# The scan stage's feed-forward by chunks of 512 tokens, with one PSUM bank for gate and one for up

### What is the reference?

```python
def _L0_ffn_ref(x, lut, gate_idx, up_idx, down_idx):
    gate = x @ lut[gate_idx].T
    up = x @ lut[up_idx].T
    h = jax.nn.silu(gate) * up
    return h @ lut[down_idx].T
...
def step(state, inp):                      # in _L1_xattn_ref
    d, b, c, u = inp
    dA = jnp.exp(d[..., None] * A)
    state = state * dA + (d * u)[..., None] * b[:, None, :]
    y = jnp.einsum('bdn,bn->bd', state, c)
    return (state, y)
...
x = x + _L0_xattn_ref(_layernorm(x), fside_BxS2xS2_0, ctx_1024)
x = x + _L0_ffn_ref(_layernorm(x), ...)
x = x + _L1_xattn_ref(ctx_1024, _layernorm(x), ...)   # y = (y + D*u) * silu(z)
x = x + _L1_ffn_ref(_layernorm(x), ...)
```

### What does the change do?

A chunk is computed over all 512 tokens at once: 12 matmuls of 512 columns into the gate bank, then 12 into the up bank. At most one chunk stands in a slot (`CHUNKS_AT`), the down halves have a table for each batch (`DOWNS_AT`), and no down half is left after slot 63. Tanh, gate product and hidden product have 512 columns each; the gate product stands behind the first scan of a slot and the hidden product behind the second. The transposes of rows and of z go through the two banks of `G` instead of the four of `Dp`, so they are spread over slots; the normalisation of a batch's rows moves to the end of the batch before. `HBUF` is 6 chunks instead of 8 halves, and `hf` and `wdn` swap places in memory. The diff, cut to its core:

```diff
-UPS_IN = {3: 2, 4: 2, 5: 2, 6: 1, 7: 2, 8: 1, 9: 2, 10: 2, 11: 1, 12: 2, 13: 2, 14: 2, 15: 1}
-DOWNS_IN = {6: 1, 7: 2, 8: 2, 9: 2, 10: 2, 11: 2, 12: 1, 13: 2, 14: 2, 15: 2, 16: 2, 17: 2}
+CHUNKS_AT = ((3, 4, 5, 6, 7, 8, 9, 10, 11, 12, 13),) + (NB - 1) * ((2, 3, 4, 5, 7, 8, 9, 10, 11, 12, 13),)
+DOWNS_AT = ({4: 1, 5: 1, 6: 1, 7: 2, 8: 1, 9: 2, 10: 1, 11: 2, 12: 1, 13: 1, 14: 3, 15: 3, 16: 3},
+            {3: 1, 4: 1, 5: 1, 6: 2, 7: 2, 8: 2, 9: 1, 10: 1, 11: 1, 12: 1, 13: 1, 14: 3, 15: 3, 16: 2},
+            {3: 1, 4: 1, 5: 1, 6: 2, 7: 2, 8: 2, 9: 1, 10: 1, 11: 1, 12: 1, 13: 1, 14: 3, 15: 3, 16: 2},
+            {3: 1, 4: 1, 5: 1, 6: 2, 7: 2, 8: 2, 9: 1, 10: 2, 11: 1, 12: 2, 13: 1, 14: 3, 15: 3})
 Z_SLOT = 6
 UPW = 2 * D
 UPBUF = 2
 DNBUF = 3
 STBUF = 3
-HBUF = 8
+HBUF = 6
...
-def halves_of_slot(g):
+def chunks_of_slot(g):
 
     b, l = divmod(g, UNITS)
-    return counted(UPS_IN, b, l) if 0 <= b < NB else []
+    return [CH * b + CHUNKS_AT[b].index(l)] if 0 <= b < NB and l in CHUNKS_AT[b] else []
+
+
+def chunks_before(g):
+
+    return sum(len(chunks_of_slot(i)) for i in range(g))
 
 
 def downs_of_slot(g):
 
+    def counted(b, l):
+        done = sum(n for slot, n in DOWNS_AT[b].items() if slot < l)
+        return [HALVES * b + done + k for k in range(DOWNS_AT[b].get(l, 0))]
+
     b, l = divmod(g, UNITS)
-    late = counted(DOWNS_IN, b - 1, l + UNITS) if b > 0 else []
-    return late + (counted(DOWNS_IN, b, l) if b < NB else [])
+    late = counted(b - 1, l + UNITS) if b > 0 else []
+    return late + (counted(b, l) if b < NB else [])
...
-        th = sb("th", [P, 2, HALF], F32)
+        th = sb("th", [P, 2, S], F32)
...
-        wdn = sb("wdn", [P, DNBUF, D], F32)
+        hf = sb("hf", [P, HBUF, S], F32)
...
-        G = ctx.enter_context(nc.psum_tensor("mix_G", [P, 2, 2, HALF], F32))
+        G = ctx.enter_context(nc.psum_tensor("mix_G", [P, 2, S], F32))
         Dp = ctx.enter_context(nc.psum_tensor("mix_Dp", [P, TT, S], F32))
         YY = ctx.enter_context(nc.psum_tensor("mix_YY", [P, 2, S], F32))
         dA = YY[:, 0, :]
         Y = YY[:, 1, :].rearrange("p (t n) -> p t n", t=TT)
-        T = G[:, :, :, :].rearrange("p q v n -> p q (v n)")
+        T = G
...
-            def rows_transposes(b):
+            def rows_transposes(b, c):
                 pe.wait_ge(norm_ready[0], TT * b + TT)
-                if b > 0:
-                    pe.wait_ge(x2_ready, b)
+                if b > 0 and c < 2:
+                    pe.wait_ge(h_ready, HALVES * b)
+                if b >= EARLY and c == 0:
+                    pe.wait_ge(rT_copied, TT * (b - 1))
+                if b >= EARLY and c == 1:
+                    pe.wait_ge(shifted, b - 1)
+                if c > 1:
+                    pe.wait_ge(lo_ready, DC * b + c - 1)
+                for t in range(TT):
+                    last = nc.tensor.transpose(T[:, c % 2, t * P:(t + 1) * P], xn[:, t, c * P:(c + 1) * P], ident[:, :])
+                last.then_inc(xT_ready, 1)
+
+            def z_transposes(b, t):
+                if t == 0:
+                    pe.wait_ge(zz_ready, TT * b + TT)
+                if t < 2:
+                    pe.wait_ge(h_ready, 2 * chunks_before(UNITS * (b + 1) + Z_SLOT) - 1 + t)
+                else:
+                    pe.wait_ge(yz_ready, TT * b + t - 1)
+                at = slice(t * P, (t + 1) * P)
                 for c in range(DC):
-                    for t in range(TT):
-                        last = nc.tensor.transpose(Dp[:, c, t * P:(t + 1) * P], xn[:, t, c * P:(c + 1) * P], ident[:, :])
-                    last.then_inc(xT_ready, 1)
-
-            def z_transposes(b):
-                pe.wait_ge(zz_ready, TT * b + TT)
-                if b + 1 < NB:
-                    pe.wait_ge(lo_ready, b + 2)
-                for t in range(TT):
-                    for c in range(DC):
-                        at = slice(t * P, (t + 1) * P)
-                        nc.tensor.matmul(Dp[:, t, c * P:(c + 1) * P], xn[:, c, at], ident[:, :],
-                                         is_transpose=True, start=(c == 0), stop=False)
-                        last = nc.tensor.matmul(Dp[:, t, c * P:(c + 1) * P], xt[:, b % 2, c, at], ident[:, :],
-                                                is_transpose=True, start=False, stop=(c == DC - 1))
-                    last.then_inc(zT_ready, 1)
-
-            def up(i):
-                b, h = divmod(i, HALVES)
-                j, half = CH * b + h // 2, h % 2
-                if h == 0:
+                    nc.tensor.matmul(T[:, t % 2, c * P:(c + 1) * P], xn[:, c, at], ident[:, :],
+                                     is_transpose=True, start=(c == 0), stop=False)
+                    last = nc.tensor.matmul(T[:, t % 2, c * P:(c + 1) * P], xt[:, b % 2, c, at], ident[:, :],
+                                            is_transpose=True, start=False, stop=(c == DC - 1))
+                last.then_inc(zT_ready, 1)
+
+            def up(j, v):
+                b = j // CH
+                if j % CH == 0 and v == 0:
                     pe.wait_ge(hi_ready, DC * b + DC)
-                    pe.wait_ge(lo_ready, b + 1)
-                pe.wait_ge(up_in[j % UPBUF], 16 * (j // UPBUF) + 16)
-                if i > 1:
-                    pe.wait_ge(h_ready, i - 1)
-                if h == 0 and b >= NB - EARLY:
-                    pe.wait_ge(rT_copied, TT * (b - 1))
-                if h == 1 and b >= NB - EARLY:
-                    pe.wait_ge(rank_read, b - 1)
-                cols = slice(half * HALF, (half + 1) * HALF)
-                for v in range(2):
-                    steps = [(c, x, part) for c in range(DC) for x, part in ((xThi, 0), (xTlo, 0), (xThi, 1))]
-                    for n, (c, x, part) in enumerate(steps):
-                        last = nc.tensor.matmul(G[:, i % 2, v, :], wup[:, j % UPBUF, part, v * D + c * P:v * D + (c + 1) * P],
-                                                x[:, c, cols], start=(n == 0), stop=(n == len(steps) - 1))
+                    pe.wait_ge(lo_ready, DC * b + DC)
+                if v == 0:
+                    pe.wait_ge(up_in[j % UPBUF], 16 * (j // UPBUF) + 16)
+                if j > 0:
+                    pe.wait_ge(h_ready, 2 * (j - 1) + v + 1)
+                if b > 0 and j == chunks_before(UNITS * b + Z_SLOT):
+                    pe.wait_ge(yz_ready, TT * b - 1 + v)
+                steps = [(c, x, part) for c in range(DC) for x, part in ((xThi, 0), (xTlo, 0), (xThi, 1))]
+                for n, (c, x, part) in enumerate(steps):
+                    last = nc.tensor.matmul(G[:, v, :], wup[:, j % UPBUF, part, v * D + c * P:v * D + (c + 1) * P],
+                                            x[:, c, :], start=(n == 0), stop=(n == len(steps) - 1))
                 last.then_inc(gu_ready, 1)
 
             def down(i):
...
                 j, half = CH * b + h // 2, h % 2
                 rows = P if h // 2 < CH - 1 else LAST
                 pe.wait_ge(dn_in[j % DNBUF], 16 * (j // DNBUF) + 16)
-                pe.wait_ge(h_ready, i + 1)
+                pe.wait_ge(h_ready, 2 * j + 2)
                 if h == 0 and b > 0:
-                    pe.wait_ge(yz_ready, b)
+                    pe.wait_ge(x2_ready, b)
+                if h == 1 and b >= EARLY:
+                    pe.wait_ge(rank_read, b - 1)
                 for t in range(HT):
-                    last = nc.tensor.matmul(Dp[:, half * HT + t, :], hf[0:rows, i % HBUF, t * P:(t + 1) * P],
+                    at = slice((half * HT + t) * P, (half * HT + t + 1) * P)
+                    last = nc.tensor.matmul(Dp[:, half * HT + t, :], hf[0:rows, j % HBUF, at],
                                             wdn[0:rows, j % DNBUF, :], start=(h // 2 == 0), stop=(h // 2 == CH - 1))
                 last.then_inc(half_done, 1)
 
...
                 n = TT * b + t
                 if t == 0:
                     pe.wait_ge(norm_ready[2], TT * b + TT)
-                    pe.wait_ge(h_ready, HALVES * (b + 2) - 1)
+                    pe.wait_ge(h_ready, HALVES * (b + 2))
                 else:
                     pe.wait_ge(rT_copied, n)
                 for c in range(DC):
...
                 if b == 0:
                     pe.wait_ge(pool_made, 9)
                 pe.wait_ge(shifted, b + 1)
+                if b < EARLY:
+                    pe.wait_ge(x2_ready, b + 2)
                 for i in range(b * TT):
                     nc.tensor.matmul(choice_bank(b, 1, 0, TT), onesb[:, :],
                                      mask_of(i).unsqueeze(1).to_broadcast([P, TT, E_N]), start=(i == 0), stop=False)
...
                                                ident[:, :])
                 last.then_inc(zT_ready, 1)
 
-            for g in range(ALL + 2):
+            for g in range(ALL + 1):
                 b, l = divmod(g, UNITS)
-                ups, downs = halves_of_slot(g), downs_of_slot(g)
+                chunks, downs = chunks_of_slot(g), downs_of_slot(g)
```

(264 more changed lines are left out.)

2 lines of the change are left out of this document (removed).

### Where does the old version spend its time?

How to read it: one execution, slowest core, us unless ns; L and a number is a source line. 1 busy time by engine, 2 the same in 40 slices (tenths; PEclk the granted TensorE clock), 3 DMA queues, 4 the chain that set the end, 5 groups by cost and what they waited for, 6 DMA issues and landing times. The chain is left out here.

```text
span 1839.7 us, 25849 instructions
## 1 busy us (share of the span) xinstructions
PE 1558.8 (85%) x9242; PEld 1269.2 (69%) x9250; DVE 1284.4 (70%) x1813; ACT 881.9 (48%) x1489; POOL 811.2 (44%) x507
## 2 busy tenths in 40 slices
PE   5857768678638997998899699978999999999897
PEld 3444445445428876786777587747899988999796
DVE  6676588685759889988997897744555555555452
ACT  3444545546334335344433533335566666666563
POOL 1010011010155455444677557466515766762555
PEclk9878879888759997998899899988999999999998
DMA  7988899986862482366349436649989999999976
GB/s 210 344 263 270 285 303 365 336 289 202 304 242 87 161 317 81 106 242 233 107 176 332 192 123 216 232 176 316 375 300 250 254 261 256 257 258 223 230 185 81
DMA packets 181267, 434.30 MB, mean 236 GB/s; under 512 B 43393, under 2 KB 45441, under 8 KB 165265
## 3 DMA queue, kind: packets, MB, share of 16 engines
q1 hardware_dynamic: 106608, 269.34, 44.0%
q0 software_dynamic: 33520, 77.37, 18.5%
q10 hardware_dynamic: 41008, 85.89, 13.0%
HBM read 235.43 MB, written 205.48 MB: 240 GB/s over the span
## 5 line engine op out<-in xcount | busy, mean ns | idle before, releaser
L1543 POOL TENSOR_TENSOR mix_st<-mix_Bb,mix_du 128x2048 f32<-128x2048 f32 x64 | 292.0, 4563 | 226.6 <-DVE mix_st L2391 218.8
L2383 DVE TENSOR_TENSOR_SCAN mix_st<-mix_YY,mix_st 128x512 f32<-128x512 f32 x256 | 311.9, 1218 | 53.5 <-ACT mix_YY L2063 38.1
L2063 ACT ACTIVATE mix_YY<-mix_dt,mix_A 128x512 f32<-128x512 f32 x256 | 176.9, 691 | 291.1 <-DVE mix_st L2383 290.7
L1757 PE MATMUL mix_G<-mix_xThi,mix_wup 128*128 128x256 f32 x1408 | 285.1, 299 | 17.7 <-issue 16.3
L1622 POOL DMA_INDIRECT out_x<-moe_ys,moe_meta x130 | 211.2, 1624 | 192.3 <-ACT moe_ys L2206 98.1
L1757 PEld LDWEIGHTS mix_G<-mix_xThi,mix_wup 128*128 128x128 f32 x1408 | 229.6, 197 | 27.9 <-issue 27.9
L1962 PE MATMUL mix_Dp<-moe_xhi,moe_whi 128*128 128x288 f32 x768 | 232.9, 303 | 1.5 <-ACT moe_xhi L2169 1.5
L1962 PE MATMUL mix_Dp<-moe_xhi,moe_wlo 128*128 128x288 f32 x768 | 227.3, 296 | 0.0
L1962 PE MATMUL mix_Dp<-moe_xlo,moe_whi 128*128 128x288 f32 x768 | 227.3, 296 | 0.0
L469 PE MATMUL front_L<-front_oh,front_pick 128*128 128x512 f32 x528 | 178.5, 476 | 44.6 <-ACT front_wst L617 28.8
L1757 PE MATMUL mix_G<-mix_xTlo,mix_wup 128*128 128x256 f32 x704 | 202.7, 288 | 0.0
(11 more groups left out here) (257 smaller groups left out, 2910.0 us busy)
## 6 DMA issues: line engine op xcount, KB each, us to landing
x_by_expert<-front_zeros ACTq DMA_DIRECT2D x16, 4480.0 KB, 24.7
mix_wup<-w_halves SPq DMA_DIRECT2D x44, 1024.0 KB, 5.1
moe_raw<-in_ew SPq DMA_DIRECT2D x32, 1280.0 KB, 7.6
moe_xt<-x_by_expert SPq DMA_DIRECT2D x128, 256.0 KB, 7.3
front_idx<-in_idx SPq DMA_DIRECT2D x44, 384.0 KB, 9.2
mix_Bb<-bc_rows SPq DMA_DIRECT2D x16, 1024.0 KB, 8.5
mix_Cb<-bc_rows SPq DMA_DIRECT2D x16, 1024.0 KB, 10.3
w_halves<-front_wst SPq DMA_DIRECT2D x44, 256.0 KB, 8.3
```

The costliest lines, as they stand in the source:

```text
L1543: nc.gpsimd.tensor_tensor(st[:, g % STBUF, :, :], Bb[:, q, :, :], du[:, k % 2, :].unsqueeze(1).to_broadcast([P, NG, S]), ALU.mult).then_in ...
L1757: last = nc.tensor.matmul(G[:, i % 2, v, :], wup[:, j % UPBUF, part, v * D + c * P:v * D + (c + 1) * P], x[:, c, cols], start=(n == 0), st ...
L2063: nc.scalar.activation(dA, dt[:, k % 2, :], ACT.Exp, scale=A[:, c, m:m + 1]).then_inc(da_ready, 1)
L2383: nc.vector.tensor_tensor_scan(r, dA, r, 0.0, ALU.mult, ALU.add).then_inc(scanned, 1)
```

### What were the times without the change?

| what | before |
|---|---|
| time, median of 3 runs (range) | 1839.77 us (1839.75 to 1839.86) |
| profiled execution: its own time / its span | 1841.45 us / 1839.7 us |
| granted TensorE clock, mean of the span | 0.914 |
| first and last gate or up matmul start | 557.4 us, 1183.6 us |
| TensorE busy: span / 600 to 650 us / 850 to 900 us | 85% / 50.00 of 50 us / 35.79 of 50 us |
| VectorE busy: span / 600 to 650 us / 850 to 900 us | 70% / 42.98 of 50 us / 47.24 of 50 us |
| granted clock in 600 to 650 us / 850 to 900 us | 1.00 / 0.80 |
| gate and up matmuls, 128 x 256 | 2112 |
| down matmuls, 128 x 512 | 352 |

### What did the forecast say?

TensorE and VectorE, chained with ScalarE, were taken to share the limit: chunk slots 415 us plus other slots 158 us make 573 us against 626 us, 53 us less; some 15 us taken off, predicting 1801 us, range 1785 to 1829 us.

### Did it help?

The kernel needs nearly the same time, 0.48% more.

| | before | after |
|---|---|---|
| time, median (range) of 6 runs each | 1839.82 us (1835.21 to 1844.22) | 1849.72 us (1845.1 to 1852.06) |
| ratio to before, 95% interval | | 1.0048 (1.0029 to 1.0068) |
| profiled execution: its own time / its span | 1841.45 / 1839.7 us | 1852.06 / 1850.3 us |
| granted TensorE clock, mean of the span | 0.914 | 0.912 |
| start of the scan of slot 0 / end of slot 63 | 525.4 / 1182.3 us | 525.8 / 1193.9 us |

The change made the kernel slower by half a per cent, and the profile puts all of it into the 64 slots: 11.2 us more there, 1.0 us less behind them, where the last down halves no longer trail the scans.

The account below looks back on a forecast made before the run.

Parts of the forecast that it names:

- the 17 other slots run at VectorE's 8.8 us plus the work put aside, say 9.3 us: Slots without a chunk between first and last gate matmul: VectorE's 8.8 us plus work put aside, 9.3 us each, 158 us.
- 44 chunk slots at 9.4 us, 415 us: Slots with a chunk: TensorE's 9.1 us with one down half, 10.6 us in some ten with two; 415 us in all.
- The 15 us taken off for such work: Deduction of some 15 us from the gain, for normalising and gating landing on the path and for single gate and up banks.
- Both sums together: Chunk slots' 415 us plus the other slots' 158 us: 573 us where the trace before has 626 us, 53 us less.
- The heavy slot of 10.93 us: Two-half slot before the change: TensorE held 10.93 us without a gap by 48 matmuls, state sums and three down halves.
- VectorE's floor: VectorE's chain with ScalarE in a slot: scans, next decays, products and gaps, 8.8 us a slot.
- the time of a chunk on TensorE: 24 gate and up matmuls of 512 columns: 5.8 us a chunk against 6.15 us, 15 us for 44 chunks.
- The fear named for the other side: TensorE stands 2.5 us per chunk slot for the one bank: 668 us, kernel end about 1880 us; chance of slower 0.08.
- The forecast's larger gain: Larger term in the chunk slots: none holds a full chunk and more than two down halves, most hold one.

### Why was the prediction wrong?

Forecast were 1801 us (1785 to 1829 us) and a gain of some 39 us; measured were 1849.72 us and a loss of 9.9 us. A slot, below, is the time from its first scan on VectorE to the first scan of the next; a batch has 16, numbered 0 to 15.

**The main cause.** The change put the four transposed tiles of z, by which VectorE multiplies the scan's result (its gating), through two PSUM banks and placed them, in TensorE's fixed order, behind a down half, behind a state sum that waits for VectorE, and behind another down half. VectorE's gating waited 16.3 us for them, and slot 6 of batches 1 to 3 grew from 32.6 to 50.0 us together, more than the whole 11.2 us by which the 64 slots grew. With all work and both banks kept and only TensorE's order in that slot changed, slot 6 took 32.7 us and the kernel 1829.2 us, ratio to before 0.9927 (0.9901 to 0.9952): the loss turned into a gain. So the two banks alone do not cost it; the order in which they are filled does. In batches 2 and 3 TensorE's granted clock was also 0.50 for 3.4 us after it had stood idle in this slot, and 1.00 throughout the slot with the order changed.

**The step that failed first: "the 17 other slots run at VectorE's 8.8 us plus the work put aside, say 9.3 us", 158 us.** These are the slots without a chunk from the first chunk on; they took 197 us: 177.9 us for the fifteen of batches 1 to 3 and 19.1 us for two of batch 0. The figure has no term for a wait for TensorE in these slots, since they hold no chunk. But slot 6 holds the z tiles and slots 0 and 1 the row transposes, and just there the diff had turned four banks into two and woven the transposes between other matmuls. The changed order in slot 6 takes 17.3 us off, and moving two row transposes ahead of a down half another 8.1 us, which leaves 172 us. The other 14 us are work put aside that takes more than the 0.5 us given to it, and waits of other kinds: slot 6 takes 10.9 us even with the order changed, as it did before the change. A further wait is in slot 48, the first of batch 3, 3.9 us longer in the changed kernel than before: its normalisation waits 5.58 us on ScalarE for a DMA that still reads the buffer. That wait was seen in the trace, not tested by a run.

**The step that was mis-sized: 44 chunk slots at 9.4 us, 415 us** (44 x 9.4 is 413.6). They took 443.8 us. The step adds up TensorE's work: 9.1 us for a slot with one down half, 10.6 us with two. Slots 9 to 13 of batches 1 to 3 took 9.0 us each, close to the 9.1 us, but not because of that sum: the two among them that hold two down halves took 9.0 and 9.1 us as well, so this was the length of VectorE's chain with ScalarE, and the agreement was in part luck. In each of those batches six of the eleven chunk slots (2 to 5, 7 and 8) also hold normalising, splitting or residual work on VectorE and took 200.4 us, 11.1 us each; these six had taken 196.5 us before. VectorE hardly waited for TensorE there, so a lighter TensorE gained nothing. The 15 us taken off for such work were too few: for these 18 slots alone the model was 18 x (11.1 - 9.4) = 31 us short. Both sums together were 68 us short of the slots; less the 15 us, that leaves 53 us, where the whole kernel missed by 49 us.

**The reading behind it.** The heavy slot of 10.93 us was read from one stretch of batch 0 and taken for the rule. In the kernel before, the 36 slots with two halves averaged 9.9 us, and twelve of them took VectorE's 8.7 us, some while TensorE was busy without a gap: it fell behind there and caught up later. The four slots over 13 us in that kernel were slot 12 of batches 2 and 3 (14.3 and 15.2 us) and slot 15 of batches 1 and 2 (13.8 and 14.8 us), and the change shortened slots 12 and 15 most: slots 9 to 15 of batches 1 to 3 fell from 215.8 to 193.2 us together, slot 12 by 14.8 us and slot 15 by 9.2 us. In slot 15 of batch 2 ScalarE had waited 2.65 and 1.91 us for gate matmuls, so TensorE's debt was paid there. In slot 12 the wait that ended last was another: ScalarE waited 10.2 us in the three batches for the store of the finished rows, and the same change moved that store two slots earlier in SyncE's list. In batch 0 the chunk slots averaged 9.2 us before and now average 9.9 us, since TensorE is the limit there: a slot of 8.8 us that holds a chunk and two down halves is followed by one of 10.6 to 11.2 us, in which VectorE waits 2.0 us for the tanh of a late gate.

**What was right.** VectorE's floor (8.8 us forecast, 8.7 us measured in the emptiest slots) and the time of a chunk on TensorE (5.8 us forecast, 5.9 us measured). But that saving, forecast as 15 us over 44 chunks, is worth little: with the chunks split back into matmuls of 256 columns the 64 slots were 3.0 us longer, and the kernel, at 1850.38 us, could not be told from the changed one. The fear named for the other side, TensorE waiting 2.5 us in each chunk slot for the one gate bank, did not come true either: the chunk slots without other work on VectorE took 9.0 us, not 11.6 us, and VectorE's wait for the tanh fell from 22.4 to 14.6 us.

**What stays open.** The forecast's larger gain was to come from spreading the chunks evenly. With the z tiles and the first row transposes both moved forward, the 64 slots took 644.9 us against 656.9 us before, and the kernel 1824.04 us, ratio 0.9912 (0.9895 to 0.9929), some 17 us of the forecast 39 us. But slot 12 of batches 1 to 3, where the store's wait had been, is 14.8 us shorter, and all other slots together are 2.8 us longer than before. No run moved the store alone. So the runs show a gain, and not how much of it the even spreading brings.

### What carries over to other kernels?

When a change moves a transfer between engines into fewer banks, write down for each tile what stands ahead of it in the producer's list and whether any of that waits for the consumer; here a state sum that waited for VectorE, and down halves, stood ahead of tiles that VectorE needed, and moving the tiles forward gave back 17.3 us. Matmuls whose result another engine is waiting for are worth trying first, and those that nobody waits for yet (a down half) behind them. And read the length of every slot, not of one, and what ended each long one: an engine can be busy all the time without setting the length, and a long slot can hang on a store.

### What did the runs show of the hardware that was not expected?

Halving the number of gate and up matmuls at twice the columns gave almost nothing by itself: with a new weight load before each, 48 of 256 columns took 6.15 us and 24 of 512 took 5.9 us, so at the full clock the cost went nearly with the columns. TensorE, at 100% busy in 600 to 650 us both before and after, does not by that set the length of a slot: in the kernel before, slot 7 of batch 0 held two halves and took 8.7 us with TensorE busy for all of it. And a wait can be paid twice: after 1.9 us without work in slot 6 of batch 2 TensorE's granted clock was 0.50 for 3.4 us, and eight transposing matmuls took 1.7 us instead of 0.9 us.
